# A banded attention layer: two key-block ends merged on GpSimd, a second PSUM bank for the relative terms, a third query buffer, another order of the turns on TensorE

**Trace summary.** How to read it: one execution, slowest core, us unless ns; L and a number is a source line. 1 busy time by engine, 2 the same in 40 slices (tenths; PEclk the granted TensorE clock), 3 DMA queues, 4 the chain that set the end, 5 groups by cost and what they waited for, 6 DMA issues and landing times.

```text
span 946.1 us, 22082 instructions
## 1 busy us (share of the span) xinstructions
PE 777.6 (82%) x8502; PEld 547.9 (58%) x8502; DVE 576.2 (61%) x1556; ACT 476.5 (50%) x1296; POOL 137.2 (15%) x239
## 2 busy tenths in 40 slices
PE   4577176898989999789999989999668999999464
PEld 2354043565666666456676666677455777777343
DVE  4334014867858777466767758885385677777222
ACT  2143032766757677456767667774015655655000
POOL 2104000011110112021011110100060012212233
PEclk9889579999999999799999999999799999999687
DMA  9837948047465776897567564521638001000232
GB/s 298 302 134 133 182 145 272 22 117 218 134 200 160 209 218 183 155 200 228 171 205 212 160 195 143 168 59 36 238 89 312 12 36 44 27 31 23 98 97 69
DMA packets 108774, 140.29 MB, mean 148 GB/s; under 512 B 8332, under 2 KB 98093, under 8 KB 107776
## 3 DMA queue, kind: packets, MB, share of 16 engines
q1 hardware_dynamic: 100224, 115.13, 39.0%
q0 software_dynamic: 8448, 23.76, 11.3%
HBM read 81.68 MB, written 59.66 MB: 149 GB/s over the span
## 4 chain that ended last, share of the span: by engine, by line
PE 59%; DVE 9%; issue 5%; DMA 5%; ACT 2%; POOL 1%; POOLq 0%; SPq 0%; DVEq 0%; ACTq 0%
PE ps L1406 11%; PE ps L1448 9%; PE ps L1598 7%; PE ps L1426 7%; PE ps L1564 7%; PE ps L1395 7%; PE ps L1298 3%; DVE far L987 3%; DMA bias<-rel 2%; PE ps L1580 2%; DMA xin<-slots 2%; DVE pT L1004 2%; PE ps L1466 1%; PE ps L1676 1%; ACT rel_out L734 1%
## 5 line engine op out<-in xcount | busy, mean ns | idle before, releaser
L784 ACT ACTIVATE prob<-ps,low 128x384 f32<-128x384 f32 (+7 forms) x256 | 190.9, 751 | 45.9 <-DVE low L991 44.5
L1406 PE MATMUL ps<-idf,prob 128*128 128x128 f32 x1152 | 172.8, 278 | 14.5 <-DVE pT L1004 12.2
L1406 PEld LDWEIGHTS ps<-idf,prob 128*128 128x128 f32 x1152 | 134.0, 143 | 54.3 <-issue 42.7
L797 ACT COPY bandT<-ps 128x384 f32<-128x384 f32 (+2 forms) x192 | 87.3, 455 | 70.9 <-PE ps L1406 68.8
L586 POOL DMA_DIRECT2D q<-qparts x96 | 53.5, 565 | 459.0 <-PE ps L1395 430.0
L987 DVE TENSOR_REDUCE far<-ps 128x1 f32<-128x640 f32 (+4 forms) x160 | 88.9, 556 | 48.6 <-PE ps L1395 32.6
L1395 PE MATMUL ps<-k,q 96*128 96x512 bf16 (+3 forms) x384 | 106.8, 337 | 7.4 <-ACT prob L784 5.9
L991 DVE CUSTOM_DVE_ANT_0 ps<-ps,bias,far 128x384 f32<-128x384 f32 x160 | 100.1, 626 | 5.7
L1448 PE MATMUL ps<-bandT,pvt 128*64 128x64 f32 x2688 | 93.9, 226 | 9.1 <-issue 6.0
L1448 PEld LDWEIGHTS ps<-bandT,pvt 128*64 128x64 f32 x2688 | 85.6, 140 | 20.1 <-issue 19.5
L848 ACT ACTIVATE xp<-ps,xlow 128x77 f32<-128x77 f32 x256 | 78.8, 361 | 31.6 <-DVE xlow L1113 31.6
(11 more groups left out here) (161 smaller groups left out, 1035.4 us busy)
## 6 DMA issues: line engine op xcount, KB each, us to landing
bias<-rel SPq DMA_DIRECT2D x48, 768.0 KB, 6.6
rel<-rel_out SPq DMA_DIRECT2D x56, 512.0 KB, 3.8
q<-qparts POOLq DMA_DIRECT2D x96, 64.0 KB, 4.1
slots<-blank SPq DMA_DIRECT2D x1, 4112.0 KB, 14.4
xin<-slots SPq DMA_DIRECT2D x8, 514.0 KB, 3.5
rel<-border POOLq DMA_DIRECT2D x1, 4096.0 KB, 21.0
bias<-rel SPq DMA_DIRECT2D x8, 512.0 KB, 5.2
pvt<-pvrows POOLq DMA_DIRECT2D x3, 1024.0 KB, 7.4
```

What stands on the lines that cost most here:

```text
L784: nc.scalar.activation(probs_of(n, 0, (i + 1) * P), score(n), ACT.Exp, bias=low[:, h % 4:h % 4 + 1], scale=-1.0).then_inc(s_exp, 1)
L797: ins = nc.scalar.copy(to, ps[:, T_BANK + 1, (a - k0) * P:(z - k0) * P].rearrange("p (k n) -> p k n", n=P))
L1406: mm = pe.transpose(ps[:, T_BANK + bank, (kb - k0) * P:(kb - k0 + 1) * P], probs_of(n, kb * P, (kb + 1) * P), idf[:, :])
```

**Starting point.**

| what | value |
|---|---|
| median of 3 runs | 958.12 us (953.91 to 962.39) |
| the profiled execution: its own time, its span | 948.1 us, 946.1 us |
| PE busy | 777.6 us, 82% |
| PEld (weight loads, overlapping PE) | 547.9 us, 58% |
| DVE busy | 576.2 us, 61% |
| ACT busy | 476.5 us, 50% |
| POOL busy | 137.2 us, 15% |
| PE busy from 200 to 650 us, in stretches of 50 us | 43.6, 46.0, 48.1, 43.1, 45.5, 48.5, 47.7, 45.9, 47.9 us |
| granted TensorE clock in the same stretches | 1.00, 1.00, 1.00, 0.92, 0.91, 1.00, 1.00, 1.00, 1.00 |

**Computes.**

```python
# B, L, D, H = 2, 1024, 256, 16; HD = 16; MAX_LEN = 256; SCALE = 4
idx = clip(k - q, -MAX_LEN, MAX_LEN) + MAX_LEN          # for every query q and key k
scores = (einsum('bhqd,bhkd->bhqk', Q, K) + einsum('bhqd,qkd->bhqk', Q, pek[idx])) / SCALE
attn = softmax(where(causal, scores, -inf))
out = einsum('bhqk,bhkd->bhqd', attn, V) + einsum('bhqk,qkd->bhqd', attn, pev[idx])
x = x + out.transpose(0, 2, 1, 3).reshape(b, s, D) @ Wo.T
```

**Change tried.** The table of the relative values gets two blocks instead of three, and its rows repeat with period 256. Once the values of a quad are made, GpSimd zeroes the lower part of the furthest block of the band (`affine_select`) and adds it to the nearest block (`tensor_tensor`), for 12 of the 16 steps, those with i of 2 and more; the relative values then go over two blocks and wait for these sums. In small steps (i below 4) the relative work takes two PSUM banks in turn, R_BANK and bank 3; the scores there have three banks instead of four and run two heads ahead instead of three. `q6` has three buffers. The keys of the second batch are loaded in six portions of two transfers, each behind a merge. TensorE's order within a head is relative work, scores, transposes, values, and values are made in halves at eight heads of a step. In the steps with i of 5 and 6 ScalarE takes some of VectorE's copies.

```diff
+PV_BLOCKS = 2
...
-    pvrows = nc.dram_tensor("pvrows", (ROW, HD), F32)
+    pvrows = nc.dram_tensor("pvrows", (2 * REL, HD), F32)
...
+        R2_BANK = S_BANK + 3
...
-        q6 = sb("q6", [STACK, 2, HEADS, P], BF16, att)
+        q6 = sb("q6", [STACK, 3, HEADS, P], BF16, att)
-        pvt = sb("pvt", [P, 3, P * HD], F32, att)
...
+        pvt = sb("pvt", [P, PV_BLOCKS, P * HD], F32, att)
...
-        pT = sb("pT", [P, 2, 4, TPB - 3, P], F32, att)
-        bandT = sb("bandT", [P, 2, 3, HEADS, P], F32, att)
+        pT = sb("pT", [P, 2, 4, 4, P], F32, att)
+        bandT = sb("bandT", [P, 7, HEADS, P], F32, att)
...
+        def turned_by_act(st, h, bank):
+            return bank == 1 or (STEPS[st][1] == 6 and h % 4 == 3) or (STEPS[st][1] == 5 and h % 8 == 7)
...
+        def banded(st, blk):
+            return (1, 4)[st % 2] + blk
+        def far_blocks(st):
+            i = STEPS[st][1]
+            return 4 if i == 7 and st % 2 == 0 else max(0, i - 2)
         def transposed(st, h, k0, k1):
             i = STEPS[st][1]
-            lo = max(0, i - 2)
+            lo = far_blocks(st)
             places = []
             if k0 < lo:
                 places.append((pT[:, (h // 4) % 2, h % 4, k0:min(k1, lo), :], k0, min(k1, lo)))
             if k1 > lo:
                 a = max(k0, lo)
-                places.append((bandT[:, st % 2, a + 2 - i:k1 + 2 - i, h, :], a, k1))
+                places.append((bandT[:, banded(st, a + 2 - i):banded(st, k1 + 2 - i), h, :], a, k1))
             return places
-        PAIR_AT = (4, 5, 7, 8, 10, 11, 13, 14)
-        QUARTER_AT = (3, 6, 9, 12)
-        def quarter_bank(st, g):
-            return R_BANK if st < LAST else S_BANK + g
-        def pair_bank(st, pair):
-            return R_BANK if st > 0 else S_BANK + 2 + pair % 2
+        PAIR_AT = (3, 4, 6, 7, 9, 10, 12, 13)
+        QUARTER_AT = (5, 8, 11, 14)
+        VALUES_AT = (0, 2, 4, 6, 9, 10, 12, 15)
+        SECOND_KEYS = {(0, 4, 3): (1, 0), (0, 3, 0): (1, 2), (0, 3, 1): (1, 4),
+                       (0, 3, 3): (2, 0), (1, 3, 0): (2, 2), (1, 3, 1): (2, 4)}
+        def is_small(st):
+            return STEPS[st][1] < 4
+        rel_uses = [(None, "pair", 0, pair) for pair in range(PAIRS)]
+        for st_ in range(LAST + 1):
+            for h_ in range(HEADS):
+                if h_ < 2 and st_ > 1:
+                    rel_uses.append((st_, ("fold", "turn")[h_], st_ - 2, 0))
+                if h_ in PAIR_AT and st_ < LAST:
+                    rel_uses.append((st_, "pair", st_ + 1, PAIR_AT.index(h_)))
+                if h_ in QUARTER_AT and st_ > 0:
+                    rel_uses.append((st_, "quarter", st_ - 1, QUARTER_AT.index(h_)))
...
+        bank_of, before, last_in, turns, last_step_of, large_heads = {}, {}, {}, {}, {}, {}
+        for where, kind, st_, at_ in rel_uses:
+            key = (kind, st_, at_)
+            if where is not None and is_small(where):
+                turns[where] = turns.get(where, 0) + 1
+                bank_of[key] = (R_BANK, R2_BANK)[turns[where] % 2]
+            elif where is not None or kind in ("fold", "turn"):
+                bank_of[key] = R_BANK
+            elif kind == "pair":
+                bank_of[key] = S_BANK + 2 + at_ % 2
+            else:
+                bank_of[key] = S_BANK + at_
...
+            before[key] = last_in.get(bank_of[key])
+            last_in[bank_of[key]] = key
+            last_step_of[key] = where
...
+        def used(kind, st, at):
+            if kind == "pair":
+                return s_rc, st * PAIRS + at + 2
+            if kind == "quarter":
+                return s_pick, 4 * st + at + 2
+            return (s_fa, st + 1) if kind == "fold" else (s_on, st + 2)
...
-            return {h % 4} if i < 4 else {2 * (h % 2), 2 * (h % 2) + 1}
+            return {n % 3} if i < 4 else {2 * (h % 2), 2 * (h % 2) + 1}
...
-            ahead_by = 3 if STEPS[n_ // HEADS][1] < 4 else 2
-            issue.setdefault(max(n_ - ahead_by, same_place[n_], -1), []).append(n_)
+            issue.setdefault(max(n_ - 2, same_place[n_], -1), []).append(n_)
...
-                return ps[:, S_BANK + h % 4, 0:(i + 1) * P]
+                return ps[:, S_BANK + n % 3, 0:(i + 1) * P]
...
-            sp.dma_start(pvrows[0:P, :], border[:, 1, 0:HD]).then_inc(s_pvd, 16)
-            sp.dma_start(pvrows[P + REL:ROW, :], border[:, 1, 0:HD]).then_inc(s_pvd, 16)
             sp.wait_ge(s_pv, 1)
-            sp.dma_start(pvrows[P:P + REL, :].rearrange("(c p) d -> p c d", p=P), pv_in[:, :, :]).then_inc(s_pvd, 16)
+            for n in range(2):
+                sp.dma_start(pvrows[n * REL:(n + 1) * REL, :].rearrange("(c p) d -> p c d", p=P), pv_in[:, :, :]
+                             ).then_inc(s_pvd, 16)
...
-                if st > 1:
-                    pool.wait_ge(s_s, (st - 1) * HEADS)
+                if st > 2:
+                    pool.wait_ge(s_s, (st - 2) * HEADS)
...
+            def merge_ends(st, quads):
+                if STEPS[st][1] < 2:
+                    return
+                for c in quads:
+                    pool.wait_ge(s_av, st * QUADS + c + 3)
+                    far_end, near_end = (bandT[:, banded(st, blk), 4 * c:4 * c + 4, :] for blk in (0, 2))
+                    nc.gpsimd.affine_select(far_end, far_end, pattern=[[0, 4], [-1, P]], compare_op=ALU.is_gt, fill=0.0,
+                                            base=0, channel_multiplier=1).then_inc(s_cut, 1)
+                    pool.wait_ge(s_cut, merges(st, c))
+                    nc.gpsimd.tensor_tensor(near_end, near_end, far_end, ALU.add).then_inc(s_mrg, 1)
+                    b, i = STEPS[st]
+                    if (b, i, c) in SECOND_KEYS:
+                        part, first = SECOND_KEYS[b, i, c]
+                        if part == 1:
+                            load_k(1, SEQ, SEQ + BANK, BANK, first, first + 2)
+                        else:
+                            load_k(2, SEQ + BANK, 2 * SEQ, 0, first, first + 2)
+            load_q(2)
+            for st in range(3, LAST + 1):
+                merge_ends(st - 3, range(1 if st > 3 else 0, QUADS))
                 load_q(st)
-                if STEPS[st - 1] == (0, 3):
-                    load_k(1, SEQ, SEQ + BANK, BANK)
-                if STEPS[st - 2] == (0, 3):
-                    load_k(2, SEQ + BANK, 2 * SEQ, 0)
+                merge_ends(st - 2, range(1))
+            merge_ends(LAST - 2, range(1, QUADS))
+            for st in range(LAST - 1, LAST + 1):
+                merge_ends(st, range(QUADS))
...
-                    if bank == 1:
-                        act.wait_ge(s_t[1], uses[1][st * HEADS + h])
-                        act.wait_ge(s_av, st * QUADS + h // 4 + 1)
-                        act.wait_ge(s_rv, 4 * st + 4)
+                    if turned_by_act(st, h, bank):
+                        if not waited and first_of_quad(st, h, True):
+                            act.wait_ge(s_av, st * QUADS + h // 4 + 1)
+                            act.wait_ge(s_rv, 4 * st + 4)
+                            waited = True
+                        act.wait_ge(s_t[bank], uses[bank][st * HEADS + h])
...
-                    copy_t(st, h)
                     if h in PAIR_AT and st < LAST:
                         rel_copy(st + 1, PAIR_AT.index(h))
+                    copy_t(st, h)
...
-                    if bank == 0:
+                    if not turned_by_act(st, h, bank):
+                        if first_of_quad(st, h, False):
+                            dve.wait_ge(s_av, st * QUADS + h // 4 + 1)
+                            dve.wait_ge(s_rv, 4 * st + 4)
...
+            def free_bank(kind, st, at):
+                key = kind, st, at
+                if bank_of[key] == R2_BANK and (before[key] is None or before[key][0:2] == ("pair", 0)
+                                                or last_step_of[before[key]] != last_step_of[key]):
+                    pe.wait_ge(s_exp, max(large_heads[key], default=-1) + 3)
+                if before[key] is not None:
+                    pe.wait_ge(*used(*before[key]))
...
-                    pe.wait_ge(s_rc, st * PAIRS + pair + 1)
+                    free_bank("pair", st, pair)
...
-                if st >= 2:
-                    done = sum(at < PAIR_AT[pair] for at in QUARTER_AT)
-                    pe.wait_ge(s_pick, 4 * (st - 2) + done + 1)
-                if st >= 3 and pair == 0:
-                    pe.wait_ge(s_on, st - 1)
...
+                if not is_small(st) and h == 1 and st > 0:
+                    for st_ in range(st):
+                        if is_small(st_):
+                            last = last_in["step", R2_BANK, st_]
+                    pe.wait_ge(*used(*last))
...
-            def values(st, c, k0, k1):
-                if k0 == k1:
-                    return
+            def values(st, c, half_c):
                 b, i = STEPS[st]
+                k0, k1 = ((i + 1) * part // 2 for part in (half_c, half_c + 1))
+                if i < 4:
```

(143 more changed lines are left out.)

11 lines of the change are left out of this document (4 added, 7 removed).

**Outcome.** Slower: a run takes 2.2% more time than it did.

The changed kernel takes 979.55 us (median of 4 runs, 974.69 to 981.43), the kernel before, in the same series, 956.01 us: a ratio of 1.0225 with a 95% interval of 1.0169 to 1.0282. It is slower by 23.5 us, where 922 us had been forecast. The ratios are worked out from the single runs and differ from the quotients of the medians by up to 0.2%, which is 2 us; where it matters, both are given.

What follows compares the result with a forecast made beforehand. The prediction took TensorE to bound the kernel where the change acts, busy 43 to 48 of every 50 us from 200 to 650 us. Its terms -26 - 10 - 6 + 6 = -36 us took 958 to 922 us, range 903 to 943.

Steps and rivals of the forecast that it cites:

- The third block of the relative values: Relative values on TensorE: dropping one of three blocks saves 0.54 us per quarter, 48 quarters, 26 us, counted whole.
- The second bank and the order: TensorE's waits of 7.4 us for picks and 4.5 us for relative-score copies: second bank and earlier relative work give 6 us.
- The keys in portions: Second batch's key load: loading in portions ends most of a 19.72 us halt; 10 us counted as gain.
- The 19.72 us that the prediction called a halt: At 374 us the bias had to wait for its transfer while the second batch's keys were loading.
- this new wait: Last key portions come close to the heads needing them; a new wait expected there, so only 10 us gain counted.
- GpSimd's sums: GpSimd's cut and sum, 2.4 us a quad, can delay only the first quarter; 6 us charged with the shorter lead.
- the shorter lead of scores: Small steps: scores run fewer heads ahead; charged together with GpSimd's work at 6 us.
- The tail at 970 us: GpSimd's 96 cuts and sums, some 115 us, slow VectorE or come late in short steps, 3 us or more each.
- A slower end: Whole kernel: the changed kernel ends slower by over 1%, chance 0.05.
- its term for the order: TensorE at the relative bank: the 6 us gain from the second bank and relative work placed ahead.
- the charge of 6 us: Cost set against the gains for GpSimd's cuts and sums and the shorter lead of scores in small steps.

**Why the prediction was wrong.**

**The main cause is the new order of work within a head; it cost 51.3 us, 44.0 of them by TensorE's list alone.** In the changed kernel all relative work shares one PSUM bank in large steps (i of 4 and more) and two in small ones; before, it had one in all. VectorE frees a bank by a pick (it takes a quarter of relative values out of PSUM) or a folded sum. TensorE now takes the relative scores and relative values of a head ahead of that head's scores and transposes, and the fold and turn back too, while VectorE kept its list: minimum, copy, then pick or folded sum. The minimum cannot start before scores that stand behind the relative work on TensorE, and the pick that frees the relative bank stands behind that minimum. TensorE therefore stood still for 34.8 us at picks (7.4 before) and 20.1 us at folded sums (1.5 before). With the old order put back on TensorE and ScalarE and all else as changed, the kernel took 928.2 us in place of 979.6, and with TensorE's old order alone 935.5 us; with the new order alone put into the kernel before, it took 1024.4 us in place of 956.0; with VectorE's picks and folded sums moved ahead of its minimum, and TensorE's order left new, it took 941.5 us.

The Trainium skill, in PSUM — Partial Sum Buffer, section Engine vs sequencer instructions, says that VectorE's queue is strictly first in, first out, and that matmuls stay in program order. The traces agree: at one such place VectorE sat idle for 0.91 us until its minimum's scores came, the last 0.5 us of it beside a complete quarter, and TensorE sat 1.62 us before a pair of relative scores while the next scores stood ready behind it.

**The third block of the relative values, counted as a gain of 26 us of TensorE's own time and counted whole: right in kind, too large by about a fifth.** Putting its matmuls back into the changed kernel with the old order cost 21.5 us (949.7 against 928.2; 19 us by the ratios).

**The second bank and the order, counted as a gain of 6 us: this is the step that failed.** The prediction said that the second bank and the relative work placed ahead should give back 6 us of 7.4 + 4.5 us of waits at the bank. It looked at TensorE's list alone and did not lay VectorE's beside it. Even the 7.4 us were less than they seemed. One wait of 4.5 us in them came at 397 us, where VectorE's pick was late because VectorE had stood still for the bias, a halt that the prediction had counted already:

```profile
DVE far L987 <- DMA bias<-rel: 9.6, 2, 9.4
...
PE ps L1298 <- DVE picked L1014: 4.5, 1, 4.5
```

The same move on TensorE cost 51.3 us in the changed kernel and 68.4 us in the kernel before, with a single bank in every step. The step with i = 6 after the first small one, from ScalarE's copy of outputs to the next, took 32.5 us before, 36.2 us changed and 31.4 us with the old order: 4.8 us lost to the order, where the kernel before lost 5.8 us by the same order (32.5 to 38.3). The small step behind it took 26.0, 25.2 and 23.4 us: 1.8 us lost, where the kernel before, with one bank, lost 4.2 us (26.0 to 30.2). So the second bank probably softened the loss in small steps and did not end it; no run has the second bank alone.

**The keys in portions, counted as a gain of 10 us: not seen.** The 19.72 us that the prediction called a halt are the time of a transfer. In it VectorE waited 9.4 us at once for the bias, and TensorE, which had other work, stood still for 4.5 us at a pick. In the changed kernel with the old order TensorE waited 20.0 us for keys in two halts, each for the last portion that a step's scores need. The transfer that ended the first halt was issued at 382.96 us, behind a merge on GpSimd, and took 11.39 us, and TensorE stood still from 384.3 us on:

```profile
382.96 11.39 DMA k<-kparts
...
419.67 11.50 DMA k<-kparts
```

These are pieces of the chain of waits of that kernel (start us, us, what). The two steps around the change of batch took 37.6 + 35.0 = 72.6 us before and 36.7 + 38.1 = 74.8 us with the old order, though the third block had gone from them as well. The prediction named this new wait and then sized it too small. In the changed kernel as it is the wait was 7.8 us. No run puts the bulk load back, so what the portions alone gain or cost stays open.

**GpSimd's sums, counted as a cost of 6 us together with the shorter lead of scores: near in size for the sums.** Leaving them out brought 6.6 us in the changed kernel, where TensorE waited 6.0 us for them; with the old order it waited 0.8 us only. The shorter lead was not tested alone. The sums do not hold VectorE up: its minimum took 626 ns with them and 626 ns without them. The Trainium skill, in SBUF — State Buffer, section Who interferes with whom, says that a VectorE addition meets GpSimd's reads when both of its inputs lie in SBUF. The minimum has one of its inputs in PSUM, and its unchanged 626 ns agrees; VectorE's additions in this stage have one input in PSUM too, so the other half of the rule was not met here.

**The tail at 970 us** named GpSimd as the strongest way to end slower. The time ended near there, but by another way: GpSimd cost 6.6 us, the order 51.3. That the two numbers are near is chance. A slower end had been given a chance of 0.05 only. The order of turns was in the diff and had no rival of its own.

**The sum by the runs is** 956.0 - 21.5 (third block) - 6.3 (all the rest but the order) + 51.3 (the order) = 979.5 us. It must close, since the terms are differences of the same runs. The prediction's own sum without its term for the order is 958 - 26 - 10 + 6 = 928 us, and the kernel with the old order took 928.2 us. That agreement is in part luck: the third block gave less than counted, no gain from the keys can be seen, and the charge of 6 us was not needed in full.

**What to carry to other kernels.**

When one engine's list is reordered, write the lists of its partners beside it and follow one buffer round the loop: who fills it, behind what its reader stands, and what that in turn needs from the first engine. Work that needs a single buffer freed is best placed behind work that the freeing engine needs first; placed ahead, it either needs a second buffer everywhere or a partner whose list is turned the same way. A load cut into portions helps only if its last portion is still early enough.

**What the runs showed that had not been expected.**

- GpSimd's cut of 128x512 took 0.635 us and its sum 1.27 us; 1.2 us had been estimated for each. The sum of one 128x1024 tile took 2.36 us, so the estimate by size held for the sum and was twice too high for the cut.
- A halt costs more than its length. In the changed kernel with the old order TensorE waited 10.09 us for keys and was then granted a clock of 0.50 (1.2 GHz) for about 4 us. Stretches of that kernel (window us: length, busy us of PE, PEld, DVE, ACT, POOL, PE clock, share of the DMA engines, GB/s) show it at 1.00 ahead of the halt, at 0.50 after it and at 1.00 again from 400 us on:

```profile
376.00:384.00 8.00, 7.96 (x132) 6.37 (x131) 6.70 (x25) 6.44 (x15) 4.93 (x7) 1.00 1.08 243
386.00:394.00 8.00, 0.00 (x0) 0.00 (x0) 0.00 (x0) 0.26 (x1) 0.00 (x0) 0.64 1.07 248
394.00:398.00 4.00, 3.60 (x38) 2.91 (x39) 1.77 (x6) 0.69 (x1) 0.00 (x0) 0.50 1.06 385
400.00:404.00 4.00, 3.90 (x43) 2.51 (x46) 3.61 (x12) 2.08 (x5) 1.92 (x2) 1.00 0.31 114
```

- The short waits for picks, 33 of at most 1.6 us, left the clock alone where they stood by themselves: from 231 to 284 us, with five of them, it was 1.00. A longer wait for a folded sum did not. TensorE stood still for 1.12 us and then for 2.08 us ahead of the turn back at 224.59 us, and from 224 to 230 us its granted clock was 0.50; seven transposes took 1.70 us there and 0.93 us at 236.20. In the stretch from 200 to 250 us the clock was 0.93, against 1.00 before and with the old order. In all, the order cost waits above all: TensorE was busy for 742.7 us with it and for 740.2 us with the old order.
